# Cross-attention and feed-forward on one core: split weights kept in device memory, projection units in other slots, context remainders on VectorE

**Trace summary.** How to read it: one execution, slowest core, us unless ns; L and a number is a source line. 1 busy time by engine, 2 the same in 40 slices (tenths; PEclk the granted TensorE clock), 3 DMA queues, 4 the chain that set the end, 5 groups by cost and what they waited for, 6 DMA issues and landing times. The chain is left out here.

```text
span 2131.6 us, 63759 instructions
## 1 busy us (share of the span) xinstructions
PE 1930.1 (91%) x23772; PEld 1437.8 (67%) x23772; DVE 1417.1 (66%) x2924; ACT 1390.5 (65%) x2447; POOL 1567.7 (74%) x1473
## 2 busy tenths in 40 slices
PE   2799989998999899989999899989998999957998
PEld 1677767776777677766777677767776777635887
DVE  4466666665666566665667566657665666637996
ACT  1577767775777577766777677757776777624665
POOL 2577887787777877787778777787778777526886
PEclk7899999999999999999999999999999999987999
DMA  4443333333333433332333333333333333001110
GB/s 136 97 103 77 84 76 97 77 98 70 101 72 86 99 94 78 91 98 54 92 76 96 81 98 78 83 82 98 79 91 93 78 96 73 16 21 40 43 47 30
DMA packets 170084, 169.46 MB, mean 79 GB/s; under 512 B 88055, under 2 KB 110839, under 8 KB 169501
## 3 DMA queue, kind: packets, MB, share of 16 engines
q1 hardware_dynamic: 169708, 165.01, 30.5%
q0 software_dynamic: 48, 0.13, 0.1%
HBM read 63.33 MB, written 17.83 MB: 38 GB/s over the span
## 5 line engine op out<-in xcount | busy, mean ns | idle before, releaser
L620 POOL TENSOR_SCALAR probs<-probs,rinv 128x1024 f32<-128x1024 f32 x512 | 589.7, 1154 | 368.6 <-DVE rinv L915 361.3
L908 DVE CUSTOM_DVE_ANT_0 s_ps<-s_ps,mask_bias 128x1024 f32<-128x1024 f32 x512 | 630.9, 1232 | 280.1 <-PE s_ps L704 270.4
L847 ACT ACTIVATE probs<-s_ps,low 128x1024 f32<-128x1024 f32 x512 | 568.4, 1110 | 1.6 <-DVE low L908 1.6
L719 PE MATMUL m_ps<-pt,v_sb 128*64 128x512 f32 x2048 | 472.2, 603 | 1.1 <-DVE pt L876 0.9
L687 PEld LDWEIGHTS t_ps<-ident,probs 64*128 64x128 f32 x8192 | 318.3, 140 | 163.4 <-issue 163.4
L876 DVE COPY pt<-t_ps 128x512 f32<-128x512 f32 x512 | 350.5, 685 | 107.1 <-PE t_ps L687 93.1
L687 PE MATMUL t_ps<-ident,probs 64*128 64x64 f32 x8192 | 353.7, 226 | 49.8 <-POOL probs L620 31.6
L818 ACT ACTIVATE pt<-t_ps 128x512 f32<-128x512 f32 x512 | 306.1, 598 | 119.9 <-PE m_ps L719 98.7
L719 PEld LDWEIGHTS m_ps<-pt,v_sb 128*64 128x64 f32 x2048 | 136.9, 138 | 265.5 <-issue 264.0
L703 PE MATMUL s_ps<-k_hi,q_hi 64*128 64x512 f32 x512 | 243.5, 476 | 1.7 <-ACT probs L847 1.7
L704 PE MATMUL s_ps<-k_hi,q_hi 64*128 64x512 f32 x512 | 243.6, 476 | 0.0
(11 more groups left out here) (151 smaller groups left out, 4807.5 us busy)
## 6 DMA issues: line engine op xcount, KB each, us to landing
q_hi<-q_hi SPq DMA_DIRECT2D x128, 128.0 KB, 2.3
q_lo<-q_lo SPq DMA_DIRECT2D x128, 128.0 KB, 2.3
raw_w<-in_wq SPq DMA_DIRECT2D x32, 256.0 KB, 4.1
raw_w<-in_wk SPq DMA_DIRECT2D x32, 256.0 KB, 2.8
wq_hi<-wq_hi SPq DMA_DIRECT2D x64, 128.0 KB, 2.3
wq_lo<-wq_lo SPq DMA_DIRECT2D x64, 128.0 KB, 2.3
raw_in<-in_ctxT SPq DMA_DIRECT2D x32, 256.0 KB, 3.9
raw_w<-in_wv SPq DMA_DIRECT2D x32, 256.0 KB, 3.8
```

The costliest lines, as they stand in the source:

```text
L620: pool.tensor_scalar(tile, tile, rinv[:, t:t + 1], 1.0, ALU.mult, ALU.mult).then_inc(normed, 1)
L719: last = pe.matmul(out, now[:, g, 2 * j + r], chunk, start=j == 0, stop=j == QT - 1)
L847: act.activation(probs[:, t % (2 * QT)], s_ps[:, t % 2], ACT.Exp, bias=low[:, t:t + 1], scale=-1.0, accum_out=rowsum[:, t:t + 1]).then_inc ...
L908: dve.tensor_tensor_reduce(out=tile, in0=tile, in1=bias, scale=1.0, scalar=LARGEST, op0=ALU.add, op1=ALU.min, accum_out=low[:, s:s + 1]).t ...
```

**Old kernel.**

- median of 3 runs: 2137.43 us (2135.79 to 2137.63)
- the profiled execution: 2133.48 us, span 2131.6 us
- TensorE busy: 1930.1 us (91%)
- GpSimd busy: 1567.7 us (74%)
- VectorE busy: 1417.1 us (66%)
- ScalarE busy: 1390.5 us (65%)
- DMA queue of SyncE: 165.01 MB, 30.5% of 16 engines' span

**Task.**

```python
# B=8, NQ=512, NKV=1024, D=256, 16 heads of 64, float32
h = layernorm(x)
q = h @ Wq.T; k, v = split(ctx @ Wkv.T)
attn = softmax(where(mask, q @ k.T / 8, -max))        # per head
x = x + (attn @ v) @ Wout.T + b_out
h = layernorm(layernorm(x)) ...                       # with gains and biases
x = x + layernorm(gelu(h @ ternary(w1).T + b1)) @ ternary(w2).T + b2
```

**Patch.** In the first batch the split and doubled weights of each quad are stored in device memory, hi and lo (`kept`). In the seven batches after it they are fetched from there into the same buffers, and the load of the raw weights, the split on GpSimd and the doubling fall away. The output units go from slots 9 and 12 to 11 and 15, the first v unit from slot 15 of the step before to slot 0 of its own, the others of v, and q, k move by a slot or stay. VectorE computes the remainders of the context pieces (as it did already for everything in the step ahead of the first batch); it waits there for GpSimd's rounded part, ahead of its other work of the slot. The order of SyncE's transfers is another one, and the loop over batches starts at 2 instead of 1.

```diff
-UNITS = {0: ("v", 0, 1), 1: ("q", 0, 1), 3: ("k", 0, 2), 4: ("k", 0, 3), 5: ("v", 0, 2), 7: ("v", 0, 3),
-         8: ("q", 1, 0), 9: ("o", -1, 0), 11: ("k", 1, 0), 12: ("o", -1, 1), 13: ("k", 1, 1), 15: ("v", 1, 0)}
+UNITS = {0: ("v", 0, 0), 1: ("q", 0, 1), 3: ("k", 0, 2), 4: ("k", 0, 3), 5: ("v", 0, 1), 7: ("v", 0, 2),
+         8: ("v", 0, 3), 9: ("q", 1, 0), 11: ("o", -1, 0), 12: ("k", 1, 0), 13: ("k", 1, 1), 15: ("o", -1, 1)}
...
-JOBS = {0: [("us", -1, 0)], 2: [("wq", 1, 0)], 3: [("xn", 1, 0)], 4: [("xn", 1, 1)], 5: [("wk", 1, 0)],
-        8: [("us", -1, 1)], 9: [("ctx", 1, 0)], 10: [("ctx", 1, 1), ("wv", 1, 0)], 11: [("ctx", 1, 2)],
-        12: [("ctx", 1, 3)], 15: [("wo", 0, 0)]}
+JOBS = {0: [("us", -1, 0)], 2: [("wq", 1, 0)], 3: [("xn", 1, 0)], 4: [("xn", 1, 1)], 5: [("wo", -1, 0)],
+        6: [("wk", 1, 0)], 8: [("us", -1, 1)], 9: [("ctx", 1, 0)], 10: [("ctx", 1, 1)], 11: [("ctx", 1, 2)],
+        12: [("ctx", 1, 3)], 14: [("wv", 1, 0)]}
...
+def from_memory(at, dn):
+
+    return not isinstance(at[0], int) or step(at) + dn >= QUADS
...
 def has_job(at, kind, dn):
 
+    if kind in WEIGHTS:
+        return valid(at, dn) and not from_memory(at, dn)
...
+def by_vector(at, kind):
+
+    return is_first(at) or kind == "ctx"
...
             def load_weights(at, kind, dn):
                 if not valid(at, dn):
                     return
+                quad = turn(at, dn)
+                if from_memory(at, dn):
+                    wait_step(sp, unit[kind[1]], at, PER_QUAD[kind[1]], PER_QUAD[kind[1]] * dn)
+                    for part, w in enumerate(of_weight(kind)):
+                        sp.dma_start(w[:].bitcast(F32), kept[kind][quad, :, part]).then_inc(fetched[kind], 16)
+                    return
...
+            def keep_weights(at, kind, dn):
+
+                if not valid(at, dn) or from_memory(at, dn):
+                    return
+                if kind == "wo":
+                    wait_step(sp, split["wo"], at, 2, 2 * dn + 2)
+                else:
+                    count = 256 if kind == "wk" else 64
+                    wait_step(sp, doubled[kind], at, count, count * dn + count)
+                for part, w in enumerate(of_weight(kind)):
+                    sp.dma_start(kept[kind][turn(at, dn), :, part], w[:].bitcast(F32)).then_inc(kept_stored, 16)
...
                     wait_step(pool, u_half_ready, at, QUAD, QUAD * dn + 2 * (m + 1))
+                    wait_step(pool, unit["o"], at, 2, 2 * dn)
...
-                        if not is_first(at):
+                        if not by_vector(at, kind):
                             wait_split(pool, at, kind, dn, 2 * m + 1)
                             pool.tensor_tensor(lo, src, hi.bitcast(F32), ALU.subtract).then_inc(split[kind], 1)
...
-                    for kind, dn, m in JOBS.get(s, []) if is_first(at) else ():
-                        if has_job(at, kind, dn):
+                    for kind, dn, m in JOBS.get(s, []):
+                        if has_job(at, kind, dn) and by_vector(at, kind):
                             src, hi, lo = operands((kind, dn, m))
                             wait_split(dve, at, kind, dn, 2 * m + 1)
                             dve.tensor_tensor(lo, src, hi.bitcast(F32), ALU.subtract).then_inc(split[kind], 1)
```

More of the change, by code:

```diff
@@ L93, in wait @@
         return
-    assert isinstance(i, int) or per + off > 0
+    assert isinstance(i, int) or 2 * per + off > 0
     eng.wait_ge(sem, per * i + off)
@@ L138, in run_loop @@
     body((-1, QUADS - 1))
-    for q in range(QUADS):
-        body((0, q))
-    with eng.Fori(1, B - 1) as b:
+    for b in range(2):
+        for q in range(QUADS):
+            body((b, q))
+    with eng.Fori(2, B - 1) as b:
         for q in range(QUADS):
@@ L145, in run_loop @@
         body((B - 1, q))
-    body((B, 0))
+    for q in range(2):
+        body((B, q))
 class Weights:
@@ L305, in _, with attention_stage @@
                                          ALU.mult, ALU.add)
-def attention_stage(nc, x, b_out, ctxT, mask, wq, wk, wv, wo, xnT, y):
+def attention_stage(nc, x, b_out, ctxT, mask, wq, wk, wv, wo, kept, xnT, y):
     with ExitStack() as ctx:
@@ L352, in attention_stage @@
         doubled = {w: sem(f"doubled_{w}") for w in ("wq", "wk", "wv")}
+        fetched, kept_stored = {w: sem(f"fetched_{w}") for w in WEIGHTS}, sem("kept_stored")
         unit = {k: sem(f"unit_{k}") for k in PER_QUAD}
@@ L376, in unit_to_evacuate, with of_weight @@
             return kind, dn + (s - 1) // SLOTS, m
+        def of_weight(kind):
+            return {"wq": (wq_hi, wq_lo), "wk": (wk_hi, wk_lo), "wv": (wv_hi, wv_lo), "wo": (wo_hi, wo_lo)}[kind]
         def part(kind, m, k, q):
@@ L401, in load_weights @@
                 elif kind == "wk":
+                    if step(at) == 0:
+                        wait_step(sp, split["wk"], at, 2, 2)
                     wait_step(sp, split["wo"], at, 2, 2 * dn - 2)
@@ L404, in load_weights @@
                     wait_step(sp, split["wq"], at, 2, 2 * dn + 2)
-                else:
[L406 to L409, removed]
+                elif step(at) < QUADS:
+                    wait_step(sp, split["wk"], at, 2, 2 * dn + 4)
+                else:
+                    wait_step(sp, split["wo"], at, 2, 2 * dn)
                 w = {"wq": wq, "wk": wk, "wv": wv, "wo": wo}[kind]
-                sp.dma_start(raw_w[:, WEIGHTS.index(kind) % 2], w[turn(at, dn)]).then_inc(loaded[kind], 16)
+                sp.dma_start(raw_w[:, WEIGHTS.index(kind) % 2], w[quad]).then_inc(loaded[kind], 16)
+            def keep_weights(at, kind, dn):
[8 more added lines that the diff above has]
+                    sp.dma_start(kept[kind][turn(at, dn), :, part], w[:].bitcast(F32)).then_inc(kept_stored, 16)
             def double_weights(at, kind):
-                if not valid(at, 1):
+                if not valid(at, 1) or from_memory(at, 1):
                     return
-                hi, lo = {"wq": (wq_hi, wq_lo), "wk": (wk_hi, wk_lo), "wv": (wv_hi, wv_lo)}[kind]
+                hi, lo = of_weight(kind)
                 wait_step(sp, split[kind], at, 2, 4)
@@ L495, in body @@
                     load_tile_in(at, kind, m)
-                load_weights(at, "wq", 1)
-                load_tile(at)
+                load_tile(at)
+                if q == QUADS - 1 and valid(at, 1):
+                    wait_batch(sp, bias_ready, at, 2, 2)
+                    stand_alone(sp, passed_sp)
+                    sp.dma_start(mask_raw[:], mask[b + 1:b + 2, :].partition_broadcast(P) if isinstance(b, int)
+                                 else mask[bass.ds(b + 1, 1), :].partition_broadcast(P)).then_inc(mask_loaded, 16)
+                keep_weights(at, "wv", 0)
+                load_weights(at, "wq", 1)
+                load_weights(at, "wo", -1)
+                if valid(at, 0):
+                    double_queries(at, 0, 1)
+                double_weights(at, "wq")
+                for kind, m in TILES_IN[RAW:2 * RAW]:
+                    load_tile_in(at, kind, m)
+                load_weights(at, "wk", 1)
+                keep_weights(at, "wq", 1)
+                keep_weights(at, "wo", -1)
                 if q == 1:
@@ L505, in body @@
                         stand_alone(sp, passed_sp)
[L506 to L518, removed]
+                    if not isinstance(b, int) or b < B:
+                        sp.dma_start(y_sb[:], y[of_batch(b)].rearrange("o p t d -> p (o t) d")).then_inc(y_loaded, 16)
+                store_tile_of_y(at)
+                double_weights(at, "wk")
+                store_tile_of_xn(at)
                 load_weights(at, "wv", 1)
[L520 to L523, removed]
                 for kind, m in TILES_IN[2 * RAW:]:
                     load_tile_in(at, kind, m)
-                load_weights(at, "wo", 0)
+                double_queries(at, 1, 0)
+                keep_weights(at, "wk", 1)
                 double_weights(at, "wv")
@@ L530, in _ @@
             run_loop(sp, body)
-            sp.wait_ge(done["o"], 2 * STEPS)
-            sp.dma_start(y[B - 1], y_sb[:]).then_inc(y_stored, 16)
             sp.wait_ge(y_stored, 16 * B)
+            sp.wait_ge(kept_stored, 16 * 2 * len(WEIGHTS) * QUADS)
             sp.wait_ge(tile_stored, 16 * 3 * STEPS)
@@ L545, in operands @@
                 return src.rearrange("p (c n) -> p c n", c=DC), xn_hi[:, DC * m:DC * (m + 1)], xn_lo[:, DC * m:DC * (m + 1)]
-            hi, lo = {"wq": (wq_hi, wq_lo), "wk": (wk_hi, wk_lo), "wv": (wv_hi, wv_lo), "wo": (wo_hi, wo_lo)}[kind]
+            hi, lo = of_weight(kind)
             return raw_w[:, WEIGHTS.index(kind) % 2].rearrange("p (c n) -> p c n", c=DC), hi[:, 0:DC], lo[:, 0:DC]
@@ L594, in body @@
                         src, hi, lo = operands((kind, dn, m))
-                        if is_first(at):
+                        if by_vector(at, kind):
                             wait_split(pool, at, kind, dn, 2 * m)
@@ L720, in values, with weights_there @@
```

(25 more changed lines are left out.)

**Estimate beforehand.** TensorE was taken to bound the attention stage. Ordinary steps -9, lockstep +21, first batch +10 and one loop turn less -3 summed to +19 us; the forecast was 2153 us, range 2112 to 2174.

**Outcome.** Slower: a run takes 1.6% more time than it did.

The changed kernel takes 2169.35 us (2167.92 to 2170.81) against 2136.61 us: the ratio is 1.0157, with a 95% interval of 1.0139 to 1.0175. It is 32.7 us slower. The profiled execution has a span of 2169.0 us.

The account below looks back on a forecast made before the run.

Parts of the forecast that it names:

- ordinary steps: Attention steps: u's remainder no longer awaited in slot 9, about 0.3 us gained per step, some 9 us over 31 steps.
- one turn less of the loop: Loop over batches: running one turn less gives back 3 us.
- lockstep: Last quad of a batch: VectorE and GpSimd await each other, 4.9 us a slot; about 3 us in each of seven batches.
- the wait of slot 9: Output unit's 1.07 us wait for u's remainder; gone in slot 11, but slot 10's transposes then wait for tile 7.
- the wait of slot 2: TensorE's wait for probabilities behind u's other split in slot 0, about 0.9 us per step; claimed to stay.
- The first batch: Start-up: 3.5 MB stored per quad, SyncE waiting for doublings, and wk loaded later; 10 us more, an estimate.
- The strongest way to the other side: Idle VectorE and GpSimd time absorbs the lockstep; context's 28.9 us and most of u's 38.4 go: 2085 us; faster: chance 0.3.

**Why the prediction was wrong in size.**

The prediction said slower, 2153 us within 2112 to 2174 (its own sum, +19 us, gives 2156); measured were 2169.35 us, 32.7 more than before instead of 16. The direction and its first reason held. Two terms of the sum failed: the gain of 9 us in the ordinary steps, of which nothing came, and the 3 us that one turn less of the loop should give back, where the jumps cost up to 11 us more than before.

Forecast and measured by places of the trace, in us (the two profiled spans differ by 37.4):

| term | forecast | measured |
|---|---|---|
| ordinary steps | -9 | +0.5 |
| seven context steps without the jumps (lockstep) | +21 | +14.5 |
| jumps of the loop | -3 | +10.9 |
| first batch | +10 | +9.8 |
| behind attention's last steps | 0 | +1.8 |

The 14.5 are seven times 2.07, the difference of the context steps without a jump; the 10.9 are the rest of those steps' 25.4.

**The main cause of the slowdown is that VectorE computes the context remainders.** The whole change made the kernel 32.7 us slower; with the remainders alone put back on GpSimd it took 2127.67 us, 41.7 less, and was 0.35% faster than before (ratio 0.9965, 0.9948 to 0.9981). Put alone into the kernel before, the same part cost 20.9 us, where 21 were forecast. The rest of the change is worth about 7 us. The prediction had this cause and, net, its size; what it missed is that nothing else of the change pays for it.

**The lockstep, forecast at 3 us in each of seven context steps.** Right as a mechanism: the timelines show rounded piece, remainder, mask, reciprocal, row scaling, rounded piece, at 4.46, 5.10 and 5.05 us from one remainder to the next (4.87 on average, forecast 4.9), and TensorE waits in slots 10, 11 and 12. The forecast had 8 us of delay in such a step against 5.2 before; the halts add up to 6.3 (2.64, 1.51 and 2.12) against 5.1. Against the kernel before a context step without a jump grew by 2.1 us (61.69 to 63.76), by 2.5 between the kernels without a loop (61.16 and 63.64). So the waits grew by some 1.2 us at most and not by 2.8, and the rest is TensorE's clock: its busy time in such a step grew by 0.9 to 1.6 us, of which the prediction, following waits only, had nothing. The net number hides two larger ones. With the remainders on GpSimd and all else as changed, such a step takes 57.19 us, 4.5 less than before (GpSimd has no weight to split there, and the pieces' loads are issued ahead of other transfers; no run told the two apart), and the lockstep costs 6.6 on top. Nearly half of the 6.6 is the clock: TensorE's busy time in the step is 56.53 us at a granted clock of 0.95 against 53.44 at 1.00, and the burst of v products behind the first wait takes 4.82 us instead of 3.65.

**The jumps of the loop, forecast as a credit of 3 us for one turn less.** It was a cost. In the kernel before, a jump made a context step 2.45 us longer; in the changed kernel 5.8 us, four times. TensorE stops at each for 2.35 to 2.6 us ahead of the first transposes, about as before, and then once more for 2.2 to 2.55 us after 13 of 16. The granted clock of a context step was 0.95 without a jump and 0.90 in the first step with one, and TensorE's busy time there 56.53 and 58.88 us. With 64 idle instructions ahead of the loop, and nothing else changed, the second stop was gone and the kernel took 2158.28 us, 11 less. At each of the two stops the trace has a 16 KB block on a queue that loads instructions. The Trainium skill ("Runtime: NRT & Kernel Launch", section "Instruction fetch mechanics") says that instructions are fetched in sequential blocks and that a taken branch out of the window forces a fetch of the target's block first. The trace agrees: at the first of the four jumps such a block starts at 756.54 and TensorE stands still from 756.85 to 759.20. That a loop start close to a block's end then makes TensorE wait for the next block as well is an inference, which the second block in the trace and the shifted start bear out. How much of the 32.7 us the jumps are stays uncertain: 11 by the steps of the two kernels with a loop (4 times 5.8 less 5 times 2.45), 8 by comparison with the steps of those without, but by medians the two kernels without a loop are still 31.9 us apart. None of the three shows the credit of 3 us.

**The ordinary step, forecast to gain 0.3 us, 9 us in all.** This is the plainest miss: it gained nothing, 54.90 and 54.92 us, and nothing between the kernels without a loop either (54.84 and 54.92). The prediction saw that the wait of slot 9 would be replaced by one in slot 10, and took the wait of slot 2 as fixed. The wait of the output unit in slot 9 (1.07 us) went, and the transposes of slot 10 wait 0.89 us for a tile that GpSimd scales behind the split of u, as the prediction said they would. That would have left 0.2. But the wait of slot 2 grew from 0.9 to 1.2 us, behind the other split of u in slot 0. GpSimd after:

```profile
410.48 1.30 POOL L615 TENSOR_TENSOR u_raw<-u_raw,u_half 128x512 f32<-128x512 f32 x1
411.98 0.94 POOL L641 TENSOR_SCALAR u_hi<-u_raw 128x512 fp32r<-128x512 f32 x1 [0.20 <-POOL u_raw L615]
413.00 1.30 POOL L644 TENSOR_TENSOR u_lo<-u_raw,u_hi 128x512 fp32r<-128x512 f32 x1
414.28 2.23 POOL L663 TENSOR_SCALAR probs<-probs,rinv 128x1024 f32<-128x1024 f32 x2
```

The rounded part of u takes 0.94 us here and 0.62 in the kernel before. In the changed kernel VectorE adds the output unit, now in slot 15, into y from 411.77 to 412.44, with both inputs in SBUF (the on-chip memory of all engines), across the start of this operation. All 27 rounding operations of u in the changed kernel that overlap with such an addition take 825 to 1028 ns (943 on average), and the other 37, as all 64 of the kernel before, 617 to 626 ns. The Trainium skill ("SBUF — State Buffer", section "SBUF: two separate sides") says that such an operation and one of GpSimd that reads SBUF exclude each other for an instruction's length; the trace agrees in direction, but the 0.32 us added are less than the 0.46 us that VectorE still ran. No run moved the addition alone; with the row scaling put ahead of the split no rounding overlapped with an addition, and all 64 took 617 to 625 ns. That the split of u ahead of the scaling holds the ordinary step is shown: with the scaling put first in the changed kernel a step took 52.36 us, and the kernel 2115.67, 53.7 less. (No run put it first in the kernel before, where the same order stands.) This also says why taking 243 us of work off GpSimd brought so little: in ordinary steps the work that went was not ahead of a tile that TensorE waited for, and what stands ahead of such a tile stayed. The failed step is that the wait of slot 2 was taken as fixed; had it been, the gain would have been 0.2 us a step, 5 to 6 us in all, and not 9.

**The first batch, forecast at 10 us.** 9.8 us by the trace (239.97 to 249.78 until step 3), 5.3 of them between the first two `x_var`, where the wait for wk's doubling grew from 8.4 to 13.9 us: its load and doubling stand behind other transfers and the stores. No experiment took this apart. That the number was met so closely is partly luck: two other kernels whose start was that of the kernel before (the one without a loop and the one with VectorE's remainders alone) took 242.38 and 243.24 us, so the start scatters by 2 to 3 us.

**The strongest way to the other side** had idle time absorb the lockstep and the waits go, leaving 2085 us. For the context wait it was right about what could be had: with the remainders on GpSimd context steps got 4.5 us shorter than before. It was wrong that VectorE's and GpSimd's idle time helps: 88.0 us of VectorE's waits for rounded pieces stand in the trace (start-up included), in an engine that is 65% busy.

**What to carry to other kernels.**

Do not hand one half of a two-step job to a second engine when both engines already feed each other once per slot: the round trip, not the busy time, sets the pace, and a halt of TensorE may be paid a second time through its clock (here most halts above 2.1 us were, those up to 1.3 us were not). When work is taken off an engine, ask first which of its operations the bottleneck waits for and what stands ahead of that one in its list; changing that order in the changed kernel was worth 53.7 us, where taking 211 us of work off GpSimd (the change without VectorE's remainders, 1567.7 to 1356.9 us) was worth about 7. Where a loop's jump costs more than before, try the loop's start at another place before looking for a reason in the work.

**What the hardware showed.**

- A halt in TensorE's work of 2.64 us was followed by 16 products at 4.82 us instead of 3.65, and the granted clock of the step was 0.95; it was 0.90 in a step that also held a jump. With no halt above 1.3 us in the step (the remainders on GpSimd, no jump) it stayed 1.00. Not every halt costs the clock: after four of the five jump stops of 2.4 to 2.7 us in the kernel before it stayed at full speed.
- A jump back stopped TensorE once (2.3 to 2.6 us) or twice (another 2.2 to 2.55 us), and 64 instructions ahead of the loop decided which. At each stop a 16 KB block of instructions was loaded, which had begun 2.2 to 2.9 us before TensorE went on.
- A rounding operation of GpSimd grew from 0.62 to 0.94 us, in 27 of 27 cases, where an addition of VectorE with both inputs in SBUF ran across its start, and in none of the 37 others.
